# Attention stage of a graph network: GpSimd's loop written out, row numbers read in place, and the reciprocal root moved to ScalarE and VectorE

### What is the reference?

```python
h = relu(layernorm(x))                      # 50000 x 128
# L0: graph attention over 12500 edges sorted by destination, 4 heads
wh = h @ W
e  = leaky_relu(s_src[src] + s_dst[dst], 0.2)
ex = exp(e - segment_max(e, dst)[dst])
x  = x + segment_sum(ex / segment_sum(ex, dst)[dst] * wh[src], dst)
h = relu(layernorm(x))
# L1: three steps of typed messages summed by destination, then a GRU cell
for _ in range(3):
    h = gru(segment_sum(W_et[type] h[src] + b_et[type], dst), h)
x = x + sigmoid([h, h1] @ i_w.T + i_b) * (h @ j_w.T + j_b)
```

### What does the change do?

GpSimd's loop is written out for all 25 tiles, and each gather reads its row numbers from the full table instead of from a small copy made just before. The reciprocal root leaves GpSimd: ScalarE takes the root (eps as its bias), VectorE the reciprocal and a shift of minus mean times reciprocal, and ScalarE scales the rows, after the weights' exponential and the copy of the types.

```diff
 GpSimd
             def fetch(i, b, w):
...
-                p.tensor_copy(row_stage[:, b, w, :],
-                              (dst_pair_idx if w else src_row_idx)[:, ks]).then_inc(a_staged[w], 1)
-                alone(pool, a_staged[w], i + 1, pool_passed)
...
-                                         bass.IndirectOffsetOnAxis(ap=row_stage[:, b, w, j:j + 1], axis=0),
+                                         bass.IndirectOffsetOnAxis(ap=idx[:, i * J + j:i * J + j + 1], axis=0),
...
-            def x1_rstd(i):
-                pool.wait_ge(a_x1_stat, i + 1)
-                need(pool, a_x1_normed, i)
-                p.tensor_tensor(a_ve[:], a_mv[:, :, 1], eps[:, 0:J], ALU.add).then_inc(mom_done, 1)
-                pool.wait_ge(mom_done, i + (dense_moments + 1))
-                p.tensor_tensor(a_rstd[:], a_ve[:], minus_half[:, 0:J], ALU.pow).then_inc(a_x1_rstd, 1)
...
-            run(pool, attend, ET, 3)
-            x1_rstd(ET - 2)
-            x1_rstd(ET - 1)
+            for i in range(ET):
+                if i + 1 < ET:
+                    fetch(i + 1, (i + 1) % 2, 1)
+                if i + 2 < ET:
+                    fetch(i + 2, i % 2, 0)
 VectorE
-            def x1_norm(i, b):
-                dve.wait_ge(a_x1_rstd, i + 1)
...
-                    ins = v.tensor_scalar(N1[:, b, js], X1[:, b, js], a_mv[:, j, 0:1], a_rstd[:, j:j + 1],
-                                          ALU.subtract, ALU.mult)
-                ins.then_inc(a_x1_normed, 1)
+            def x1_rstd(i):
+
+                dve.wait_ge(a_x1_sd, i + 1)
+                need(dve, a_x1_normed, i)
+                v.reciprocal(a_rstd[:], a_sd[:]).then_inc(a_x1_inv, 1)
+                dve.wait_ge(a_x1_inv, i + 1)
+                v.scalar_tensor_tensor(out=a_shift[:], in0=a_mv[:, :, 0], scalar=-1.0, in1=a_rstd[:],
+                                       op0=ALU.mult, op1=ALU.mult).then_inc(a_x1_rstd, 1)
...
                 if not first:
-                    x1_norm(i - 1, 1 - b)
+                    x1_rstd(i - 1)
...
-                need(dve, a_x1_rstd, i)
...
-                need(dve, a_x1_normed, i)
+                need(dve, a_x1_rstd, i)
 ScalarE
+            def x1_sd(i):
+
+                act.wait_ge(a_x1_stat, i + 1)
+                need(act, a_x1_inv, i)
+                a.activation(a_sd[:], a_mv[:, :, 1], ACT.Sqrt, bias=eps[:, 0:1]).then_inc(a_x1_sd, 1)
+
+            def x1_norm(i, b):
+
+                act.wait_ge(a_x1_rstd, i + 1)
+                need(act, a_x1_turned, i - 1)
+                need(act, a_f1_stored[b], uses(i, b, MOVED))
+                for j in range(J):
+                    js = slice(j * D, (j + 1) * D)
+                    ins = a.activation(N1[:, b, js], X1[:, b, js], ACT.Identity, bias=a_shift[:, j:j + 1],
+                                       scale=a_rstd[:, j:j + 1])
+                ins.then_inc(a_x1_normed, 1)
...
             def attend(i, b, last):
+                if not (isinstance(i, int) and i == 0):
+                    x1_sd(i - 1)
                 if not last:
                     sources(i + 1, 1 - b)
...
                 a.activation(types[:, all_of(i)], typ[:, b, :], ACT.Copy).then_inc(a_types, 1)
+                if not (isinstance(i, int) and i == 0):
+                    x1_norm(i - 1, 1 - b)
                 if not last:
                     scaled(i + 1)
```

More of the change, by code:

```diff
@@ L242, in gnn_kernel @@
         a_mv = sb("a_mv", [P, J, 2])
-        a_ve = sb("a_ve", [P, J])
+        a_sd = sb("a_sd", [P, J])
+        a_shift = sb("a_shift", [P, J])
         a_rstd = sb("a_rstd", [P, J])
@@ L329, in gnn_kernel @@
         a_open = sem("a_open")
-        a_staged = [sem(f"a_staged{w}") for w in range(2)]
         a_rows_in = [sem(f"a_rows_in{b}") for b in range(2)]
@@ L350, in gnn_kernel @@
         a_x1_stat = sem("a_x1_stat")
+        a_x1_sd = sem("a_x1_sd")
+        a_x1_inv = sem("a_x1_inv")
         a_x1_rstd = sem("a_x1_rstd")
@@ L766, in fetch @@
             def fetch(i, b, w):
[L768 to L774, removed]
-                p.tensor_copy(row_stage[:, b, w, :],
-                              (dst_pair_idx if w else src_row_idx)[:, ks]).then_inc(a_staged[w], 1)
-                alone(pool, a_staged[w], i + 1, pool_passed)
-                rows, wide, table = ((XS, D, h0_rows), (XD, 2 * D, node_pairs))[w]
+                if i >= 2 and w == 0:
+                    pool.wait_ge(a_src_turned, i - 1)
+                elif i >= 2:
+                    pool.wait_ge(a_dst_turned, i - 1)
+                    pool.wait_ge(a_kept, i - 1)
+                rows, wide, table, idx = ((XS, D, h0_rows, src_row_idx), (XD, 2 * D, node_pairs, dst_pair_idx))[w]
                 for j in range(J):
                     p.indirect_dma_start(rows[:, b, j * wide:(j + 1) * wide], None, table,
-                                         bass.IndirectOffsetOnAxis(ap=row_stage[:, b, w, j:j + 1], axis=0),
+                                         bass.IndirectOffsetOnAxis(ap=idx[:, i * J + j:i * J + j + 1], axis=0),
                                          ).then_inc(a_rows_in[b], 16)
-            dense_moments = 5 * NG
-            def x1_rstd(i):
-                pool.wait_ge(a_x1_stat, i + 1)
-                need(pool, a_x1_normed, i)
-                p.tensor_tensor(a_ve[:], a_mv[:, :, 1], eps[:, 0:J], ALU.add).then_inc(mom_done, 1)
-                pool.wait_ge(mom_done, i + (dense_moments + 1))
-                p.tensor_tensor(a_rstd[:], a_ve[:], minus_half[:, 0:J], ALU.pow).then_inc(a_x1_rstd, 1)
[L793 to L799, removed]
             fetch(0, 0, 0)
@@ L1082, in _ @@
             run(dve, attend, ET, 3)
-            x1_norm(ET - 1, (ET - 1) % 2)
+            x1_rstd(ET - 1)
             dve.wait_ge(got_ready, NB // TB)
@@ L1314, in _ @@
             run(act, attend, ET, 3)
+            x1_sd(ET - 1)
+            x1_norm(ET - 1, (ET - 1) % 2)
             new_rows(ET - 1, (ET - 1) % 2)
```

### What does the profiler show before the change?

The page is one execution under the profiler, slowest core; times in us unless marked ns, Lnnn a source line. Parts: engine busy times, 40 slices in busy tenths (PEclk is TensorE's granted clock), DMA queues, the critical chain, the costliest instruction groups (busy, mean ns, idle before and its releaser), DMA issues. The chain is left out here.

```text
span 2606.5 us, 36548 instructions
## 1 busy us (share of the span) xinstructions
PE 2207.7 (85%) x7534; PEld 1259.5 (48%) x7534; DVE 1799.5 (69%) x3162; ACT 1379.3 (53%) x2429; POOL 1666.1 (64%) x1678
## 2 busy tenths in 40 slices
PE   6998999999999999999555556569987996888876
PEld 3554455555555555555233333346654664455544
DVE  5665666667667667666377777769986996666664
ACT  5776777877877877877232222235442443222222
POOL 3345666766766766764477777467747774677765
PEclk9999999999999999999766666589998998988888
DMA  3446554454454454453234444312211222111121
GB/s 118 133 134 113 118 142 130 122 143 130 120 145 130 118 146 130 118 146 115 80 109 112 111 115 113 89 40 59 56 47 42 61 57 53 32 47 48 47 53 39
DMA packets 263787, 251.74 MB, mean 97 GB/s; under 512 B 67112, under 2 KB 203329, under 8 KB 263738
## 3 DMA queue, kind: packets, MB, share of 16 engines
q1 hardware_dynamic: 203490, 206.22, 28.1%
q0 software_dynamic: 59200, 44.60, 8.0%
q10 hardware_dynamic: 1048, 0.40, 0.1%
HBM read 84.79 MB, written 166.80 MB: 97 GB/s over the span
## 5 line engine op out<-in xcount | busy, mean ns | idle before, releaser
L733 POOL TENSOR_TENSOR arena<-arena 128x500 f32<-128x500 f32 x300 | 373.8, 1248 | 378.4 <-ACT arena L1242 351.8
L827 POOL DMA_INDIRECT work<-h_rows,row_stage x300 | 400.5, 1335 | 139.8 <-POOL row_stage L824 69.9
L969 DVE SCALAR_TENSOR_TENSOR bank<-bank,bias_h,arena 128x500 f32<-128x500 f32 x300 | 223.3, 744 | 204.7 <-PE bank L1449 199.1
L780 POOL DMA_INDIRECT arena<-h_rows,row_stage x200 | 255.2, 1276 | 94.8 <-issue 48.8
L1449 PE MATMUL bank<-arena,Whh 128*128 128x500 f32 x600 | 301.9, 585 | 6.1 <-DVE arena L984 6.1
L1442 PE MATMUL bank<-arena,Whh 128*128 128x500 f32 x600 | 304.0, 588 | 1.4 <-DVE edge_cols L920 0.9
L1447 PE MATMUL bank<-arena,Whh 128*128 128x500 f32 x600 | 301.3, 584 | 0.0
L1553 PE MATMUL bank<-work,Wet 128*128 128x500 f32 x600 | 273.5, 600 | 24.4 <-DVE work L1115 24.4
L1237 ACT ACTIVATE arena<-bank,bias_g 128x500 f32<-128x500 f32 x300 | 203.3, 678 | 113.1 <-PE bank L1442 112.9
L1418 PEld LDWEIGHTS bank<-ident,arena 128*125 128x125 f32 x1200 | 177.8, 188 | 144.2 <-issue 134.1
L1242 ACT ACTIVATE arena<-bank,bias_g 128x500 f32<-128x500 f32 x300 | 203.1, 677 | 65.1 <-PE bank L1447 39.9
(11 more groups left out here) (187 smaller groups left out, 4512.6 us busy)
## 6 DMA issues: line engine op xcount, KB each, us to landing
h_rows<-arena SPq DMA_DIRECT2D x100, 448.0 KB
h_rows<-arena SPq DMA_DIRECT2D x200, 224.0 KB
arena<-in_x SPq DMA_DIRECT2D x100, 224.0 KB
out<-arena SPq DMA_DIRECT2D x100, 224.0 KB
h_rows<-work SPq DMA_DIRECT2D x75, 224.0 KB
work<-slot_type SPq DMA_DIRECT2D x25, 250.0 KB, 4.2
work<-slot_dst SPq DMA_DIRECT2D x24, 250.5 KB, 3.5
h_rows<-zero_rows SPq DMA_DIRECT2D x25, 224.0 KB
```

What stands on the lines that cost most here:

```text
L733: p.tensor_tensor(Keep[:, l % 2, :], Zg[:, l % 2, :], Fd[:, par * LANES + l, :] if s == 0 else Hd[:, l, :], ALU.mult).then_inc(d_keep, 1)
L780: p.indirect_dma_start(rows[:, b, j * wide:(j + 1) * wide], None, table, bass.IndirectOffsetOnAxis(ap=row_stage[:, b, w, j:j + 1], axis=0) ...
L827: p.indirect_dma_start(HG[:, b, j * D:(j + 1) * D], None, h_rows[t], bass.IndirectOffsetOnAxis(ap=row_stage[:, b, 0, j:j + 1], axis=0),).t ...
L969: v.scalar_tensor_tensor(out=n_banks[q % 3], in0=n_banks[q % 3], scalar=bias_h[:, 2:3], in1=Rg[:, b, :], op0=ALU.add, op1=ALU.mult).then_i ...
```

### How long did it take before?

| what | us |
|---|---|
| median of 3 runs (2608.68 to 2612.54) | 2609.35 |
| profiled execution, its own time | 2608.27 |
| its span | 2606.5 |

### What happened to the run time?

Run time went down by 2.3%.

The changed kernel takes 2549.66 us (median of 4 runs, 2546.41 to 2553.13) against 2610.94 us before: ratio 0.9766, 95% interval 0.9748 to 0.9783, or 61 us less.

A forecast was written before the change was run, and what follows sets the result against it. The prediction took GpSimd to bound the attention stage at about 15.8 us a tile; a tile of 13.4 us, 24 times 2.4 us or 57 us less, gave 2553 us, range 2532 to 2588.

The forecast's parts named there:

- GpSimd's own program of gathers, pauses, copies and the power: Attention stage: GpSimd bounds the kernel at about 15.8 us a tile, 10.2 us of it eight gathers of 1278 ns.
- 57 us, 24 tiles of 2.4 us: Attention stage: the expected saving, with a tile of 13.4 us after the change against about 15.8 us before.
- 76 us: Attention stage: the most to be saved, up to 3.2 us a tile over 24 full tiles, giving 2533 us; not all expected.
- 12.6 us a tile: GpSimd in the attention stage: what stays after the change, eight gathers and eight pauses.
- a loop through ScalarE and VectorE: Attention stage: another loop comes close to GpSimd's, so not all of the 76 us is expected; tile taken as 13.4 us.
- a table load ahead of the exponentials: ScalarE, two loads per tile, 1.28 us seen: the exponentials' load delays the weights VectorE needs by 1 to 2 us.
- near 11.8 us: VectorE's tile: 15.0 us less the 2.70 us wait and about 1.1 us scaling, plus reciprocal, small product and two handshakes.
- The way to the other side: Attention stage: loads, root, copies, exponentials and scalings in one serial loop with VectorE's scans, about 16 us, 2615 us; slower 0.05.

### Why was the prediction right?

- **What bounded the kernel before.** The prediction said that GpSimd's own program of gathers, pauses, copies and the power sets the attention stage's tile of 15.8 us, and not VectorE, which waited 2.70 us for the power in the tile it read (3.2 us on average, 66.7 us in 21 tiles). The runs show it by parts: with the row numbers read in place and the power left on GpSimd the kernel took 2580.51 us (28 less than 2608.06), with the root moved and the copies kept 2592.72 us (15 less), and in both GpSimd waited for no other engine. Moving the power ends VectorE's wait for it, yet brings the smaller part.

- **The main cause of the gain.** Copies (0.57 us a tile), the longer pauses behind them (twice 0.93 instead of 0.30 us) and the add and power (1.3 us) left GpSimd, the engine that set the tile. The tile went from 15.8 to 13.65 us and the stage from 428.1 to 370.6 us, 57.5 of the 61 us. The prediction had 57 us, 24 tiles of 2.4 us. That the two sums agree so well is in part luck: the 24 steps from tile to tile gave 52.3 us, and 5.0 us came at the stage's start, which the forecast did not count.

- **Why it is not 76 us.** The prediction said that GpSimd alone would come down to 12.6 us a tile, but that a loop through ScalarE and VectorE, with a table load ahead of the exponentials that delays VectorE by 1 to 2 us, would stop the tile at 13.4 us. That loop does stop the tile: with a gather less per tile the kernel took 2546.33 us and kept tiles of 13.6 us, while GpSimd waited 27.0 us for buffers. With one operand of VectorE's last scan moved to PSUM, GpSimd got through the stage's gathers 14.9 us sooner, and the kernel took 2550.64 us, no less. VectorE waits 1.67 us a tile for the weights, inside the 1 to 2 us of the forecast. The size, 13.4 instead of 13.65 us, was off by 0.25 us a tile, about 6 us over 24 tiles. With the root, its loads and a gather left out together the tile was 12.2 us, where the prediction had put VectorE without the loads' delay near 11.8 us.

- **The term that was mis-sized.** GpSimd's 12.6 us took gathers of 1278 ns as given. They grew to 1388 ns, so GpSimd needs 13.5 us (13.2 us with the root and its loads left out) and not 12.6. They grew because 21 of the 163 that start between 1325 and 1600 us now do so under one of VectorE's two sum scans with 0.37 to 1.11 us of it left, and such a gather is held up until the scan is nearly done: 2.00 to 2.13 us under the last scan, 1.21 us once one operand of that scan was in PSUM. This did not show in the time, because the other loop is as long: with the root and its loads out the time was the same within the interval (2546.51 us; the stage 9.8 us shorter), with both the root and a gather out it fell to 2521.53 us. Had only one of the two limits been real, one of the two alone would have brought most of that. The growth also explains why the halves bring 28 and 15 us, not 61: gathers grew in each half as well, to 1412 and 1351 ns. By an estimate from these means that is 1.07 and 0.58 us a tile, against 0.88 us once in the changed kernel; the difference makes 18 us over 24 tiles, which is what is missing.

- **The way to the other side.** A serial loop of 16 us, with both loads and the scalings in it, would have cost the gain. It did not come about. The scalings run behind the exponentials, where VectorE does not need ScalarE (its waits for ScalarE are 38.3 us for the weights and once 0.4 us for the root), and in every other tile the root's load runs while ScalarE waits.

- **The loads.** Each took 1283 ns here, and the exponential began 1.29 us after its load had begun, the load 0.02 us after the activation ahead of it. The Trainium skill (ScalarE: Activation LUTs, What ACT_TABLE_LOAD costs) gives about 1283 ns for the load, which the trace agrees with, and a drain of about 1380 ns more for every switch, which no row of this stage shows.

### What carries over to other kernels?

Before removing work from the engine that sets a stage, measure the next loop in the same units (us per tile) and expect the gain to end there; a second limit can lie so close that shortening either one alone brings almost nothing (about 3 us each here), and only shortening both shows it (28 us). An engine whose gaps are all its own issue and its own copies can be the limit at three quarters busy, as GpSimd was before. An engine that waits for nobody need not be the only limit: after the change GpSimd waited for nobody, and one gather less per tile took about 3 us off. The function of another activation table cost two loads of 1283 ns per turn of this loop, and what counted was whether the consumer was waiting at that point.

### What did the runs show of the hardware?

A gather issued by GpSimd that starts while VectorE runs an instruction with two operands in SBUF does not proceed until that instruction is nearly done. In the changed kernel, from 1325 to 1600 us, 36 gathers that started with VectorE idle took 1.21 us each. Nine that started under the last scan, with 0.98 to 1.11 us of it left, took 2.00 to 2.13 us; those under the two sum scans took what was left of the scan and 1.02 us more. Nine that started under a `tensor_tensor` with both operands in SBUF and about 0.55 us left took 1.62 to 1.65 us, while twelve under one with one of its operands in PSUM and 0.4 us left took 1.21. With one of the last scan's operands in PSUM, ten gathers that started under it took 1.21 us. A gather of the changed kernel that starts 0.1 to 0.2 us ahead of a scan took 1.21 us too, and the scan its usual 1.25. So the length of a gather depends on where it falls in VectorE's program, and a change that shifts the two against each other moves it: 1278 ns on average before, 1388 after.

Two operands in SBUF are not the only case. Eight gathers that started under a `tensor_scalar` with one SBUF input (L1001, 0.28 us left) took 1.36 to 1.37 us; no run here varies that instruction.

The Trainium skill (SBUF — State Buffer, Who interferes with whom) states that a VectorE instruction with two SBUF inputs contends with a GpSimd instruction that reads SBUF, and that one with at most one SBUF input, outside the modes that use both of VectorE's port pairs, does not. The trace agrees on the two scans, by 2.13 against 1.21 us. A gather reads its row numbers from SBUF; that this read is what waits, and whether the `tensor_scalar` runs in one of the excepted modes, no run here shows.
